# Zero matmuls on TensorE between two GNN layers and in the first four chunks of the second

## What was changed

A helper writes zeros (a 1x128 row of ones times a 1x512 row of zeros, both bf16) into PSUM bank 3, with no semaphore behind it. Bank 3 holds sums of layer 0 and is used again by the projection from loop step 3 on. The helper runs 44 times between the layers, once the last sums of layer 0 have left the bank, then 6 times behind each of the eight query units of chunk 0, and 3 times behind each unit of chunks 1 to 3: 164 matmuls in all.

```diff
             slot_queries(NC - 1)
 
+            def keep_busy(n):
+
+
+                for _ in range(n):
+                    mm(bank(3), ones_b[0:1, :], zb[:, :], start=True, stop=True, skip_group_check=True)
+
...
                                   start=(x == 0), stop=(x == 2))
                 last.then_inc(S["qe_done"], 1)
+                if c < 4:
+                    keep_busy(6 if c == 0 else 3)
...
+            pe.wait_ge(S["a_added"], 3 * C)
+            keep_busy(44)
             for c in range(-1, C + 5):
                 queries(c, 7)
                 queries(c + 1, 0)
```

## The computation

```python
h = jnp.maximum(_layernorm(x), 0.0)
x = x + segment_sum((h @ W)[src] * edge_weight[:, None], dst) + b          # layer 0
h = jnp.maximum(_layernorm(x), 0.0)
q, k, v = h @ Wq + bq, h @ Wk + bk, h @ Wv + bv                             # layer 1
logits = sum(q[dst] * k[src], per head) / sqrt(32)
alpha = exp(logits - segment_max(logits, dst)) / segment_sum(...)
sa = (segment_sum(v[src] * alpha, dst) + h @ Wskip + bskip) @ Wo + bo
x1 = _layer_norm(h + sa, g1, be1)
out = x + _layer_norm(x1 + relu(x1 @ W1 + b1) @ W2 + b2, g2, be2)
```

## Where the time went without the edit

| | us |
|---|---|
| median of three runs | 1285.08 |
| the profiled execution, its own time | 1280.7 |
| its span | 1278.9 |
| TensorE busy, VectorE busy, GpSimd busy | 1059.5, 882.7, 856.9 |
| starts of the transposes of the logits (line 1585), chunks 0 to 4 | 614.16, 633.95, 658.31, 683.01, 708.20 |

### One profiled run, no edit

How to read it: one execution, slowest core, us unless ns; L and a number is a source line. 1 busy time by engine, 2 the same in 40 slices (tenths; PEclk the granted TensorE clock), 3 DMA queues, 4 the chain that set the end, 5 groups by cost and what they waited for, 6 DMA issues and landing times.

```text
span 1278.9 us, 22172 instructions
## 1 busy us (share of the span) xinstructions
PE 1059.5 (83%) x5367; PEld 790.0 (62%) x5367; DVE 882.7 (69%) x2351; ACT 566.2 (44%) x1525; POOL 856.9 (67%) x885
## 2 busy tenths in 40 slices
PE   0259787787787878784678999999999999999996
PEld 0147555454454555452456888878878888788875
DVE  7718644445444454433778999999999999999962
ACT  3101111111111111113366777777777777777672
POOL 2477777777777777764777677677677677677600
PEclk9779888888878888887689999999999999999999
DMA  8383554545545454446877777877877877887600
GB/s 253 112 220 111 150 171 138 158 138 150 151 139 156 133 157 144 145 146 215 272 213 227 226 237 236 253 230 237 244 236 232 242 244 230 238 250 226 202 24 21
DMA packets 119134, 240.01 MB, mean 188 GB/s; under 512 B 22290, under 2 KB 69043, under 8 KB 119016
## 3 DMA queue, kind: packets, MB, share of 16 engines
q0 software_dynamic: 53504, 164.28, 43.9%
q1 hardware_dynamic: 65512, 74.31, 18.5%
HBM read 213.32 MB, written 25.19 MB: 186 GB/s over the span
## 4 chain that ended last, share of the span: by engine, by line
PE 64%; DMA 14%; POOL 8%; DVE 5%; issue 5%; ACT 2%; SPq 0%; DVEq 0%; ACTq 0%
PE ps L1638 16%; DMA gather_region<-h_tab,src_e 12%; PE ps L1433 11%; PE ps L1572 10%; PE ps L1683 7%; PE ps L1697 7%; POOL gather_region L524 5%; POOL gather_region L554 3%; PE ps L1461 2%; PE ps L1468 2%; PE ps L1662 2%; PE ps L1694 1%; DMA wide_region<-in_L_gnn_Wq 1%; DVE wide_region L960 1%; PE ps L1423 1%
## 5 line engine op out<-in xcount | busy, mean ns | idle before, releaser
L554 POOL DMA_INDIRECT gather_region<-kv_tab,src_e x416 | 432.5, 1040 | 164.0 <-issue 106.7
L524 POOL DMA_INDIRECT gather_region<-h_tab,src_e x416 | 398.7, 958 | 144.5 <-issue 88.3
L1433 PE MATMUL ps<-gather_region,wide_region 128*128 128x256 f32 x832 | 269.2, 471 | 92.8 <-DMA gather_region<-h_tab,src_e 92.1
L1433 PEld LDWEIGHTS ps<-gather_region,wide_region 128*128 128x128 f32 x832 | 184.2, 235 | 171.8 <-issue 145.2
L1638 PE MATMUL ps<-wide_region,slot_region 128*128 128x264 f32 x832 | 219.0, 403 | 3.9 <-issue 2.8
L1572 PE MATMUL ps<-final_region,slot_region 128*128 x1248 | 174.8, 283 | 28.8 <-DMA final_region<-q_tab 13.1
L1638 PEld LDWEIGHTS ps<-wide_region,slot_region 128*128 128x128 f32 x832 | 152.4, 195 | 32.6 <-issue 10.4
L1572 PEld LDWEIGHTS ps<-final_region,slot_region 128*128 128x128 bf16 x1248 | 120.8, 100 | 66.3 <-issue 39.9
L1133 DVE TENSOR_TENSOR wide_region<-gather_region,ps 128x512 f32<-128x512 f32 x208 | 138.9, 681 | 21.8 <-PE ps L1572 14.0
L1140 DVE TENSOR_REDUCE logits<-wide_region 128x16 f32<-128x512 f32 x208 | 134.4, 666 | 0.9
L664 ACT ACTIVATE wide_region<-iota_j,loc_e 128x128 f32<-128x128 f32 x416 | 132.0, 390 | 0.0
(11 more groups left out here) (293 smaller groups left out, 1206.6 us busy)
## 6 DMA issues: line engine op xcount, KB each, us to landing
final_region<-q_tab SPq DMA_DIRECT2D x78, 192.0 KB, 3.6
final_region<-loc_lin SPq DMA_DIRECT2D x104, 128.0 KB, 5.0
gather_region<-h_tab,src_e POOLq DMA_INDIRECT x416, 2.8
gather_region<-kv_tab,src_e POOLq DMA_INDIRECT x416, 4.3
ux_tab<-slot_region SPq DMA_DIRECT2D x25, 256.0 KB, 2.8
slot_region<-ux_tab SPq DMA_DIRECT2D x25, 256.0 KB, 4.8
kv_tab<-slot_region SPq DMA_DIRECT2D x25, 224.0 KB
q_tab<-slot_region SPq DMA_DIRECT2D x25, 192.0 KB, 2.9
```

The costliest lines, as they stand in the source:

```text
L524: pool.indirect_dma_start(G0[:, par * CT + j, :], None, h0_tab, bass.IndirectOffsetOnAxis(src_e[:, t:t + 1], 0)).then_inc(landed[(par * CT ...
L554: pool.indirect_dma_start(KV[:, par * CT + j, :], None, kv_tab, bass.IndirectOffsetOnAxis(src_e[:, t:t + 1], 0)).then_inc(landed[(par * CT ...
L1433: mm(one(sums_a(par), r[t]), A0[:, par, j, :], G0[:, par * CT + j, :], start=False, stop=True, skip_group_check=True).then_inc(S["l0_mm"], 1)
```

## Forecast, written ahead of the run

It took TensorE as mostly not the bound where the change acts, with GpSimd's gathers only 1 us behind the weighted values and VectorE limiting gains. 3 us lost and 5 us won gave 1283 us, range 1275 to 1293.

## Timing with the edit

New time over old: 1.0297, so slower.

| | before | after |
|---|---|---|
| median, us | 1285.07 (1282.97 to 1287.78, 4 runs) | 1321.76 (1318.25 to 1328.72, 4 runs) |
| ratio to before, 95% interval | | 1.0297 (1.0259 to 1.0334) |
| the profiled execution, its own time, us | 1280.7 | 1323.45 |
| its span, us | 1278.9 | 1321.6 |
| starts of the transposes of the logits, chunks 0 to 4 | 614.16, 633.95, 658.31, 683.01, 708.20 | 636.86, 664.77, 695.09, 724.23, 749.63 |

The kernel became slower by 2.97%; the two medians are 36.7 us apart. Lines in the file moved: the queries are now line 1578 (1572 before), the transpose of the logits 1593 (1585), the sums 1646 (1638), and the matmuls of the helper are line 1562.

The account below looks back on a forecast made before the run.

Parts of the forecast that it names:

- the highest chance to no change: Whole kernel: chance 0.53 for a time within 0.5%, against 0.27 for faster by over 0.5% and 0.20 for slower.
- What bounds the kernel here: First chunks: TensorE mostly not the bound; weighted values ready at 627.5, 1 us before the thirty-third gather, due near 628.5.
- One zero matmul at 0.21 to 0.25 us: Each added matmul of 512 columns: 0.21 to 0.25 us at full clock, twice that cold.
- The 44 end before 599.7: Between the layers: the 44 zero matmuls take about 10 us from 586.6 and end before 599.7.
- Three microseconds lost in chunk 0: Six fillers per query unit: chunk 0 about 4 us later, 1 of it slack, so 3 us lost on chunk 2's gathers.
- Five microseconds won in chunks 1 to 3: Half clock removed in the first chunks: 1.5 to 2 us won per chunk after fillers and VectorE's limit, 5 us in all.
- The strongest way to slower: Clock falls anyway: the 44 take 21 us, end 8 us late; chunk 0 fillers cost several us; about 1296 us; slower 0.20.

## Review

### Why the prediction was wrong

The prediction gave 1283 us (1275 to 1293) and the highest chance to no change. The measured 1321.76 us is outside the range and on the other side. The zero matmuls of the change are called fillers below; a unit is one of the eight groups of six query matmuls of a chunk.

**The main cause.** The zero matmuls have one row of contraction, and such matmuls did not keep TensorE's clock at full speed. With TensorE at work almost without a break, the granted clock was 0.50 (1.2 GHz) from about 590 to 669 us. The same 164 matmuls with 128 rows of the same zeros held it at 1.00 from 580 to 620 us, and that kernel took 1286.25 us instead of 1321.76. At half clock the fillers behind the query units were pure delay, and they kept the units at half clock too: with the fillers of chunk 0 alone the clock was 0.50 from 600 to 640 us, where the kernel before had 0.67 and 0.69 in the two halves of that stretch. In chunk 0 a unit with six of them took 4.06 us, where the kernel before did one in about 1.4 us (eight in 11.5 us), so the weighted values that free GpSimd's buffers came at 652.32 instead of 626.33, and GpSimd stood still for 26.29 us. The fillers of chunk 0 alone cost 20.2 us, the three behind each unit of chunks 1 to 3 about 16 us, the 44 between the layers nothing that could be measured (ratio 1.0003).

**What bounds the kernel here.** The prediction said that TensorE mostly isn't the limit in the first chunks and that the chain from queries to the weighted values of chunk 0 had only 1 us of slack before GpSimd would wait. The slack was read rightly, and it is why each microsecond of filler in chunk 0 counted: with the fillers of chunk 0 alone the ninth query unit began 32.5 us after the first instead of 12.2, GpSimd waited 20.17 us, and the kernel lost 20.2. With such fillers TensorE was the limit there.

**One zero matmul at 0.21 to 0.25 us.** This is the step that failed. The prediction took it for granted that a filler runs at full clock and keeps it there, and on that it subtracted the half clock of the first chunks as removed. The runs showed the half clock with one-row fillers and the full clock with 128 rows. Its own sizes for either level were right: matmuls of 512 columns started every 0.43 us in the changed kernel, and 44 took 9.66 us with 128 rows (0.22 us each, at full clock). The Trainium skill, "TensorE: Matmul & The Clock Gate", section "Wait — 56ns, not 53.3ns?", gives 426.7 and 215.7 ns for 512 columns, and both traces agree with it. The same page of the Trainium skill says, under "What's actually happening", that the clock depends on "how busy the PE has been recently". The trace of the changed kernel shows TensorE busy for 20.00 us from 600 to 620 at a clock of 0.50, so busy time as the profile counts it did not bring the clock back here; the same matmuls with 128 rows kept it.

**The 44 end before 599.7.** The prediction gave the 44 fillers between the layers 10 us and had them end before the queries' data were in. They took 15.79 us, and the queries began 2 to 3 us late. That alone cost nothing measurable: with these 44 and no other fillers the ratio was 1.0003.

**Three microseconds lost in chunk 0.** This was the prediction's price for the six fillers behind each unit there. Mis-sized for the change as it is: 20.2 us. For fillers that do hold the clock it was about right: with 128 rows the transpose of the logits of chunk 1 came 49.5 us after the end of layer 0 (636.90 less 587.39) instead of 47.4 (633.95 less 586.60), 2.2 us late, and leaving out the six of chunk 0 then gave back 2.4 us, with an uncertainty of nearly that size.

**Five microseconds won in chunks 1 to 3.** The prediction counted this for the half clock removed. With one row the half clock was not removed, and about 16 us were lost. With 128 rows of zeros in all places the three steps between the transposes of chunks 1 and 4 took 71.0 us instead of 74.3, 3.3 us less, and the time was still 0.16% over before; with the same fillers but none in chunk 0 these steps took 76.8 us, so a gain there isn't shown by these single executions. That last kernel had a clock of 0.91 or more in every stretch of 20 us from 580 to 780, and its ratio was 0.9997: the better clock, less the time that the fillers took themselves, was worth nothing that could be measured. How much each of the two is worth alone was not separated. VectorE, busy 18.95 of 20 us from 680 to 700 with 128 rows in all places, may leave little to win; that wasn't tested by itself. Measured from the end of layer 0, the kernel with 128 rows in all places was 1.1 us ahead at the transpose of chunk 4; where that goes stays open, as the rest of the kernel took between 570.7 and 576.5 us in the eight profiled executions of this document.

**The strongest way to slower.** The prediction named a clock that falls all the same, as in layer 0 with TensorE busy three quarters of the time, and gave it 1296 us. It had the half clock but not its reason: the clock fell with TensorE busy all the time, because the fillers have one row. The size was too small in two terms: "several us" for the fillers of chunk 0 were 20, and the fillers of chunks 1 to 3, with 16, were left out of it. It was too large in one: the 44 were 2 to 3 us late and not 8, as the first of them still ran at full clock. The cost in chunk 0 could have been worked out: eight units of 1.46 + 2.6 us are 32 us, where the kernel before had its eighth unit done 11.5 us after the first began.

### What to carry to other kernels

Dummy work on TensorE is not free, since an engine takes its work in order: price it at half clock too, and don't put it between a consumer that waits and the matmul that it waits for. If it is to hold the clock, check in the granted clock of one trace that it does; here matmuls with 128 rows of contraction did and with one row didn't. Before that, ask what the slow clock costs: here a nearly full clock in the first chunks, paid for with three fillers behind each unit of chunks 1 to 3, brought nothing that could be measured.

### What the runs showed of the hardware

- Matmuls with one row of contraction, 512 columns each: 44 of them back to back, and the clock fell to 0.50 within 6 us of their start. With six of them behind every six query matmuls of 128 rows it stayed there through chunk 0, though TensorE was busy 20.00 of 20 us between 600 and 620. With 128 rows of zeros in the same places it was 1.00 from 580 to 620; with 128 rows of ones, where TensorE stood still for 4.31 us ahead of the queries, it was 0.98 and then 0.85.
- After 13 to 14 us of standing still the query units without fillers brought the clock back from 0.50 to 1.00 by 606 us; with six one-row matmuls behind each unit, and none ahead of the first, it was 0.50 from 600 to 640.
- With 128 rows, zeros and ones gave nearly the same time: 1.0016 and 1.0004 of before.
- A one-row matmul takes as long as one with 128 rows at the same clock: at 0.50, one started every 0.43 us (27 of them from 589.5 to 600.6), and three with the last one's end took 1.46 us against 1.49 us with 128 rows; at 1.00 three one-row matmuls took 0.82 us and three of 128 rows 0.81 us.
